# A six-layer local-attention network on eight cores: the same operations in another order on all four engines

**Profile.** How to read it: one execution, slowest core, us unless ns; L and a number is a source line. 1 busy time by engine, 2 the same in 40 slices (tenths; PEclk the granted TensorE clock), 3 DMA queues, 4 the chain that set the end, 5 groups by cost and what they waited for, 6 DMA issues and landing times.

```text
span 793.6 us, 22018 instructions; the slowest of 8 cores (776.8 to 793.6 us)
## 1 busy us (share of the span) xinstructions
PE 652.8 (82%) x8880; PEld 411.2 (52%) x8880; DVE 565.7 (71%) x1240; ACT 410.5 (52%) x864; POOL 413.0 (52%) x317
## 2 busy tenths in 40 slices
PE   2743868999999665998888999799889889899885
PEld 1411323555565322666666666566666656666564
DVE  5799532365655555778886898789788888788863
ACT  2422632245435223456664675566566656566664
POOL 1143000000000079777986897688787887787740
PEclk9975885599988967999998999999999999999997
DMA  8800000000000011222234221422152125122220
GB/s 272 273 0 0 1 3 0 1 1 1 1 1 0 25 50 47 55 54 55 58 77 147 65 66 48 169 62 55 51 191 57 50 58 189 43 65 65 53 73 17
DMA packets 24581, 49.64 MB, mean 63 GB/s; under 512 B 4832, under 2 KB 8928, under 8 KB 23584
## 3 DMA queue, kind: packets, MB, share of 16 engines
q1 hardware_dynamic: 23520, 47.18, 20.1%
q10 hardware_dynamic: 960, 1.06, 0.5%
HBM read 22.92 MB, written 0.26 MB: 29 GB/s over the span
## 4 chain that ended last, share of the span: by engine, by line
PE 31%; SPq 12%; DMA 9%; issue 6%; ACT 3%; POOL 2%; DVE 2%; POOLq 0%; ACTq 0%; DVEq 0%
DMA lay_val<-lay_v_tok 9%; SPq L1088 8%; PE lay_qk L1118 6%; PE lay_ring L1123 6%; PE lay_ring L1219 5%; PE lay_ring L1194 5%; SPq L1086 3%; PE lay_ring L1206 3%; PE lay_ffn_x L1256 2%; PE lay_ring L1151 2%; ACT lay_v_tok L1325 2%; SPq L1084 1%; PE lay_ring L1167 1%; ACT lay_sq L1296 1%; POOL lay_rn L1590 1%
## 5 line engine op out<-in xcount | busy, mean ns | idle before, releaser
L1599 POOL TENSOR_TENSOR lay_qka<-lay_qkc,lay_qks 128x512 f32<-128x512 f32 x96 | 119.9, 1270 | 66.9 <-DVE lay_qks L1431 66.6
L1590 POOL TENSOR_TENSOR lay_rn<-lay_n2c,all_minus_half 128x16 f32<-128x16 f32 x48 | 139.5, 2906 | 3.8 <-DVE lay_n2c L1418 3.3
L1118 PE MATMUL lay_qk<-all_w_qkv,all_x 128*128 128x512 f32 x192 | 111.2, 667 | 2.7 <-DVE lay_qks L1431 1.5
L1610 POOL TENSOR_TENSOR lay_qkr<-lay_qka,lay_rn 128x512 f32<-128x512 f32 x96 | 98.6, 1048 | 3.8
L1431 DVE TENSOR_TENSOR lay_qkc<-lay_qk,lay_cos 128x512 f32<-128x512 f32 x96 | 66.1, 688 | 29.9 <-ACT lay_sq L1296 25.8
L115 POOL TENSOR_TENSOR lay_ln_rstd<-lay_ln_vareps,all_minus_half 128x4 f32<-128x4 f32 x1 | 1.0, 1007 | 158.1 <-DVE lay_ln_vareps L109 158.1
L1123 PEld LDWEIGHTS lay_ring<-all_ident,lay_qkr 128*128 128x128 f32 x384 | 45.5, 147 | 53.4 <-issue 42.0
L1123 PE MATMUL lay_ring<-all_ident,lay_qkr 128*128 128x128 f32 x384 | 61.2, 284 | 12.0 <-POOL lay_qkr L1610 9.9
L1194 PE MATMUL lay_ring<-lay_val,lay_pT 64*32 64x64 f32 x3072 | 38.0, 239 | 34.2 <-DMA lay_val<-lay_v_tok 34.2
L1431 DVE TENSOR_TENSOR lay_qks<-lay_qk,lay_sin 128x512 f32<-128x512 f32 x96 | 65.2, 679 | 0.0
L1331 ACT ACT_TABLE_LOAD x48 | 61.6, 1283 | 0.9
(11 more groups left out here) (211 smaller groups left out, 1388.0 us busy)
## 6 DMA issues: line engine op xcount, KB each, us to landing
lay_val<-lay_v_tok SPq DMA_DIRECT2D x144, 128.0 KB, 2.5
all_w_qkv<-w_qkv SPq DMA_DIRECT2D x6, 1536.0 KB, 8.3
lay_val<-lay_v_tok SPq DMA_DIRECT2D x94, 64.0 KB, 2.1
all_w_o<-w_o SPq DMA_DIRECT2D x6, 512.0 KB, 9.1
all_w_heads<-w_heads SPq DMA_DIRECT2D x1, 2048.0 KB, 12.4
all_w<-w SPq DMA_DIRECT2D x6, 341.0 KB, 7.9
all_w<-w SPq DMA_DIRECT2D x6, 192.0 KB, 9.4
rwkv_w_kvr<-w_kvr SPq DMA_DIRECT2D x1, 768.0 KB, 11.0
```

The lines of the kernel that those rows point to most:

```text
L1118: pe.matmul(qk_ps[j][:], x0[:, at:at + P], w_qkv[:, l % 2, c0:c0 + BANK], start=True, stop=True).then_inc(proj[w], 1)
L1590: pool.tensor_tensor(rn[:, w, :], n2c[:, w, :], shared.minus_half[:, 0:HEADS], ALU.pow).then_inc(rnorm[w], 1)
L1599: pool.tensor_tensor(half(qka[:, w, :], j), half(qkc[:, w, :], j), half(qks[:, w, :], j), ALU.add).then_inc(rotated[w], 1)
L1610: pool.tensor_tensor(heads(qkr[:, w, :])[:, :, j * HALF:(j + 1) * HALF], cut(qka[:, w, :], j), rn[:, w, :].unsqueeze(2).to_broadcast([P, H ...
```

**Starting point.**

| what | value |
|---|---|
| median of 3 runs (lowest to highest) | 800.66 us (799.96 to 804.49) |
| the profiled execution | 795.39 us |
| its span on the slowest core, number 3 | 793.6 us |
| spans of the eight cores | 776.8 to 793.6 us |
| mean granted TensorE clock of the cores | 0.902 to 0.928 |
| busy in the span: TensorE, VectorE, ScalarE, GpSimd | 652.8, 565.7, 410.5, 413.0 us |
| L1194, mix matmuls: idle time before them, released by the values' transfers | 34.2 us |
| L1590, powers on GpSimd, of one | 2906 ns |

**Task.**

```python
for i in range(DEPTH):                     # 6 layers, width 128, 16 heads of 64
    x = attn_layer(shift_tokens(x), Wqkv[i], q_scale[i], k_scale[i], Wo[i]) + x
    x = ffn_layer(shift_tokens(x), ln_g[i], ln_b[i], W1[i], b1[i], W2[i], b2[i]) + x

def attn_layer(x, Wqkv, qs, ksc, Wo):
    q, k, v = split_heads(x @ Wqkv)
    q = l2norm(q) * qs
    k = l2norm(k) * ksc
    q = q * cos * scale + rotate_half(q) * sin * scale
    k = k * cos * inv + rotate_half(k) * sin * inv
    # windows of 32 queries; each sees its own 32 keys and the 32 before
    sim = einsum('bhwie,bhwje->bhwij', q, k2) * 8.0
    attn = softmax(where(mask, -max, sim))
    return merge_heads(einsum('bhwij,bhwje->bhwie', attn, v2)) @ Wo

def ffn_layer(x, g, bln, W1, b1, W2, b2):
    xn = layernorm(x) * g + bln
    a, gate = split(xn @ W1 + b1)
    return a * gelu(gate) @ W2 + b2
```

**Modification.** The functions stay as they are. The lists in the loops of TensorE, ScalarE, VectorE and GpSimd are put in another order, some operations are taken for another step (the projections of queries both for step n+2, values both for step n+1), and the loop starts one turn earlier to make up for it. The transfers' list on SyncE is not touched.

```diff
--- before.py
+++ after.py
@@ -1064,7 +1064,7 @@
 
         span = lambda at: ((slice(0, 64), slice(at, at + P)), (slice(64, P), slice(at + 1, at + 1 + P)))
         cut = lambda a, j: a[:, j * BANK:(j + 1) * BANK].rearrange("p (h d) -> p h d", d=HALF)
-        first, last = -2, STEPS + 1
+        first, last = -3, STEPS + 1
         block = ctx.enter_context(nc.Block())
 
         @block.sync
@@ -1263,27 +1263,27 @@
             pe.wait_ge(pads_done, 5)
             for n in range(first, last):
                 score(n)
-                project_v(n, 1)
                 ffn_turn_back(n - 1)
-                project(n + 1, Q, 1)
+                project(n + 2, K, 0)
                 ffn_up(n - 1, ffn_gate, GATED, gates)
-                project(n + 2, K, 0)
+                project(n + 2, K, 1)
+                ffn_up(n - 1, ffn_x, 0, vals)
                 turn_probs(n, 0)
                 turn_probs(n, 1)
-                ffn_up(n - 1, ffn_x, 0, vals)
+                project(n + 2, Q, 0)
                 mix(n)
-                project(n + 2, K, 1)
+                project(n + 2, Q, 1)
                 turn_k(n + 1, 0)
                 turn_att(n, 0)
-                turn_k(n + 1, 1)
                 turn_att(n, 1)
+                project_v(n + 1, 0)
                 ffn_down(n - 1)
                 project_out(n)
+                turn_k(n + 1, 1)
                 turn_q(n + 1, 1)
-                project(n + 2, Q, 0)
+                ffn_turn(n)
                 turn_q(n + 1, 0)
-                ffn_turn(n)
-                project_v(n + 1, 0)
+                project_v(n + 1, 1)
 
         @block.scalar
         def _(eng):
@@ -1383,24 +1383,24 @@
             eng.wait_ge(x0_in, 2)
             eng.wait_ge(const_in, 48)
             for n in range(first, last):
-                attention_out(n - 1, 0)
-                attention_out(n - 1, 1)
-                keys_out(n, 0)
-                square(n + 1, K, 1)
-                keys_out(n, 1)
-                queries_out(n, 1)
                 queries_out(n, 0)
-                square(n + 1, Q, 0)
-                values_out(n, 0)
                 values_out(n, 1)
                 affine(n - 1)
                 exp(n, 0)
-                square(n + 1, Q, 1)
+                square(n + 2, K, 0)
                 exp(n, 1)
+                square(n + 2, K, 1)
                 probs_out(n, 0)
                 probs_out(n, 1)
                 gelu(n - 1)
-                square(n + 2, K, 0)
+                keys_out(n + 1, 0)
+                attention_out(n, 0)
+                attention_out(n, 1)
+                square(n + 2, Q, 0)
+                values_out(n + 1, 0)
+                square(n + 2, Q, 1)
+                keys_out(n + 1, 1)
+                queries_out(n + 1, 1)
 
         @block.vector
         def _(dve):
@@ -1545,22 +1545,22 @@
             every, lower, upper = slice(0, PAIRS), slice(0, PAIRS // 2), slice(PAIRS // 2, PAIRS)
             for n in range(first, last):
                 add_attention(n - 1)
-                norm_sums(n + 1, K)
+                weigh(n + 1, Q, 1)
                 ffn_statistics(n - 1)
-                weigh(n + 1, Q, 0)
+                norm_sums(n + 1, Q)
                 ffn_normalise(n - 1)
                 softmax_shift(n, 0)
                 softmax_shift(n, 1)
-                weigh(n + 1, Q, 1)
+                weigh(n + 2, K, 0)
                 sums(n)
-                norm_sums(n + 1, Q)
+                weigh(n + 2, K, 1)
                 attention(n, 0, every)
                 attention(n, 1, lower)
                 attention(n, 1, upper)
                 gated_product(n - 1)
-                weigh(n + 2, K, 0)
+                norm_sums(n + 2, K)
                 add_ffn(n - 1)
-                weigh(n + 2, K, 1)
+                weigh(n + 2, Q, 0)
 
         @block.gpsimd
         def _(pool):
@@ -1628,14 +1628,14 @@
                 pool.tensor_copy(mask8[:, t, :].rearrange("p (h k) -> p h k", h=PAIRS),
                                  mask[:, t:t + 1, :].to_broadcast([P, PAIRS, 2 * WIN])).then_inc(mask_done, 1)
             for n in range(first, last):
-                tables_ahead(n + 1)
-                rotate(n + 1, Q)
-                reciprocal_norms(n + 1, Q)
-                scale_to_one(n + 1, Q)
-                rotate(n + 2, K)
                 reciprocal_deviation(n)
                 reciprocal_norms(n + 2, K)
+                tables_ahead(n + 1)
+                rotate(n + 2, Q)
                 scale_to_one(n + 2, K)
+                reciprocal_norms(n + 2, Q)
+                scale_to_one(n + 2, Q)
+                rotate(n + 3, K)
 
 
 def build(nc, ins, out):
```

**After the run.** The kernel now needs 4.7% less time.

| | before | after |
|---|---|---|
| median, us (lowest to highest) | 800.95 (799.96 to 804.49) | 769.42 (760.22 to 787.09) |
| ratio, 95% interval | 1 | 0.9534 [0.9441, 0.9626] |
| profiled execution, us | 795.39 | 766.33 |
| its span on the slowest core, us | 793.6 (core 3) | 764.5 (core 4) |
| first mix to last mix, mean of eight cores, us | 452.5 | 420.7 |

In two of the four executions of after the cores of one die ran at a lower granted clock and took longer; the median counts them, the ratio leaves them out. The last two lines are worked out from the timelines: the start of the 1-column matmul L1189 ahead of the last mix, less that of the first. They leave out the part of the program ahead of the layers, which the change doesn't touch.

The account below looks back on a forecast made before the run. TensorE was taken to set the layer stage's pace, with the mix waiting for the values' transfers. From 800.7 us, 34 us of waits go (767) and 2 us of new waits come back: 769 us, between 757 and 785.

Parts of the forecast that it names:

- the whole wait, 24 x 1.4 = 34 us: Layer stage, TensorE: the mix's mean wait of 1.4 us a step for the values' transfers goes, 34 us over 24 steps.
- new waits: Layer steps: small waits give back about 0.1 us a step, 2 us, as VectorE's 16.6 us stand in steps of 18.6.
- work to do during the softmax: TensorE has K, gate, K, values and Q to do in the softmax's about 5.3 us; the mix should find both inputs ready.
- the second half's late projection: Second half of the values, projected only behind the scores (610.91), copied until 612.66; its five transfers land last.
- the 2.5 to 3 us estimated: Second half's copy beside the scores instead of until 612.66: estimated gain of 2.5 to 3 us against the softmax.
- The early start: First half projected behind the attention's turns, second ahead of the scores: both groups of value transfers leave earlier.
- The feared way to the slower side: First values wait for the keys' copy behind ScalarE's gelu; holding TensorE 1.9 us a step gives about 812 us; slower: 0.07.

**Why the prediction was right, and where its sum was not.**

**The time, 769 us, was met: the median is 769.42, and the ratio, 0.9534 [0.9441, 0.9626], makes 763.6 us of the 800.95 before.** The range of 757 to 785 us held both. That the median came within half a microsecond is luck, as the terms of the sum show.

**The main cause is the values' transfers.** In the kernel before, the mix waited for them for 30.7 us in the mean of the cores; in the changed one, for 0.4 us at most. In the old order with the values alone projected and copied earlier, the time from the first mix to the last fell from 452.5 to 428.1 us, 24.4 of the 31.8 us that the whole change saves there. In the old order with eight of the ten transfers of a step left out, it fell to 428.6. In the new order with nothing put back but the copy of the first half, the wait returned (23.4 to 29.7 us on the eight cores), and the stretch rose from 420.7 to 441.3 us.

**The step that was mis-sized: that the whole wait, 24 x 1.4 = 34 us, would come back, less 2 us for new waits.** The wait was 34.2 us on the slowest core, which the prediction read, but 30.7 in the mean of the cores; leaving eight of the ten transfers out took nearly all of it away and gave back 23.9 us. The wait for the exp did not take its place there (4.9 to 5.5 us, before 4.5 to 5.8); pauses at the mix that the profile puts down to nothing grew to 7.5 to 9.2 us from 0 to 2.4, and why stays open. The new waits were more than the 2 us given back: in the changed kernel the first values wait 4.1 to 4.6 us for the keys' copy alone. Some 7.4 of the 31.8 us came from the rest of the new order, which the prediction named as work to do during the softmax but gave no price. With the values alone moved early, 1.1 us of matmuls left the stretch between scores and mix, and TensorE waited 18.6 to 23.6 us for the exp; in the changed kernel, where other matmuls fill that stretch, 6.1 to 8.4. Moving 0.83 us of them, the feed-forward block's, behind the mix took 6.6 us of the gain away again (426.0 against 419.4 us) and brought the exp wait to 20.6 to 23.7 us. How the 7.4 us divide among the other moved operations was not tried. The two errors, 10 us too much for the transfers and nothing for the filling work, nearly cancelled.

**Part of the gain is in TensorE's busy time, which the sum left out.** Of the 31.8 us between the first mix and the last, in the mean of the cores, 22.4 are idle time of TensorE (50.5 to 28.1 us) and 9.4 are busy time (402.0 to 392.6) for the same matmuls. The granted clock of that stretch was 0.97 to 0.99 on the cores of before and 0.99 to 1.00 after. Before, it fell to the lower of its two levels, 1.2 GHz, 42 times on the eight cores together, and at 34 of these falls the idle time just before was that ahead of the mix; after, it fell 9 times. An estimate from the mean clocks (1 less the clock, times the stretch) is 9.6 us lost before and 1.7 after, so the clock may account for most of the 9.4; no run holds it apart. With the transfers left out in the old order the busy time fell as well, by 3.8 us.

**Which half of the values mattered was told only in part.** The prediction put the second half's late projection, behind the scores, first. Its copy did end some 2.4 us earlier against the softmax's first maximum (0.96 us behind it before, 1.47 ahead of it after), hardly less than the 2.5 to 3 us estimated. But the chain of waits of before runs from the first half's copy (609.23) through nine issues in a row (0.5 to 0.6 us each but one of 1.17, the last at 615.62) and 3.87 us of landing to the mix at 619.53: the queue of issues, not the second copy, was the bound. In the new order with the second half alone projected behind the scores again, the mix waited only 0.3 us a step for transfers. That kernel still gave back 18.1 of the 31.8 us, because the scores then waited 16.8 to 22.0 us for the copy of the queries, which the second half's matmuls had covered. The Trainium skill, page "Perfetto Trace Analysis", section "What 'DMA-bound' means", counts as one kind of bound an issuing sequencer whose track is solid with DMA slices; the trace of before agrees, with that track filled from 609.85 to 616.2 but for one gap of 0.37 us, at a DMA share of only 0.28 (600 to 700 us).

**The early start was right.** In the new order the first half is copied at 604.41, and its issues begin at 605.04, 4.8 us ahead of the second half's at 609.85, so the two groups no longer queue; the mix starts 0.2 us behind the copied probabilities. The Trainium skill, page "DMA: Bandwidth & Descriptors", section "Rules for kernel authors", advises issuing a transfer early, computing, and waiting for it late. The trace agrees: the same ten transfers, with medians of 2.0 to 2.5 us to landing in both kernels, held the mix for 30.7 us in one order and for 0.4 at most in the other.

**The feared way to the slower side did not come.** The first values do wait for the keys' copy, which stands behind the gelu and its table switches, but for 0.2 us at a time in the steady steps, and 3.9 to 4.7 us in all on the eight cores of another execution, where the slower case needed 1.9 us a step. TensorE reached these matmuls hardly earlier than the copy ended, so the chain was tight but short enough.

**What to carry to other kernels.**

When the wait ahead of an operation is put down to a transfer, follow the chain back to its first piece: here a row of small transfers on one queue was bound by its first source and by the issues in a row, so the first half of the data had to move early, not only the late one. Price such a wait by leaving the transfers out in one run: 30.7 us of wait were worth 24. Not all of the wait's idle time came back, since pauses came up where it had stood; and some busy time came back with it, since TensorE's clock fell less often. The rest of the gain is in independent matmuls placed where TensorE would wait for the softmax and for the queries' copy, and each placement should be looked at for the copy that it covers: 1.1 us of matmuls taken out of the softmax brought some 16 us more wait for the exp.

**What was not expected of the hardware.**

**TensorE pauses within a block of small matmuls, with nothing waited for in the profile.** A score block of the changed kernel, core 3:

```profile
510.31 1.36 PE L1167 MATMUL lay_ring<-lay_kT,lay_qT 64*32 64x64 f32 x115
...
512.56 0.34 PE L1167 MATMUL lay_ring<-lay_kT,lay_qT 64*32 64x64 f32 x13 [0.88 <-issue]
```

From 340 to 735 us such pauses sum to 5.9 us in 9 score blocks on this core. The kernel before has them too: 3.8 to 7.6 us ahead of or within the score blocks over the whole span of a core, 6.8 to 8.7 after. The commonest step takes 17.6 to 17.7 us (70 of the 184 on the eight cores) and the mean is 18.29; the pauses stand in some of the longer steps. Their cause wasn't tried.

**The slowest core is chosen ahead of the layers.** In the profiled execution of the changed kernel the first mix starts between 301.3 us (core 6) and 324.1 us (core 4), while first mix to last takes 418.0 to 425.1 us on every core. Busy time by stretch from 0 to 300 us, core 4 and then core 2, with the granted clock as the third number from the end:

```profile
0.00:300.00 300.00, 233.62 (x750) 111.49 (x751) 165.44 (x445) 106.46 (x290) 29.69 (x34) 0.76 0.14 42
```

```profile
0.00:300.00 300.00, 224.53 (x913) 108.45 (x914) 180.38 (x468) 113.38 (x304) 52.27 (x49) 0.86 0.14 44
```

Core 4 ran at a granted clock of 0.76 there and ended last, at 764.5 us; core 2 ran at 0.86 and ended at 739.6. This scatter in a part that no experiment touched is as large as most differences between the kernels above, which is why the stretch from mix to mix decided them.
